# A new order of all engines' steps, and new engines for some of them, in a two-layer cross- and self-attention kernel

## The diff under test

The steps and what they compute stay; the order on every engine and the engines of some steps are found anew. The estimated times change: a hand-over from one engine to another is now TAIL of the giver and HOP of the taker, where it was HOP of the taker alone; TensorE's parts are priced by the columns of their matmuls; a TensorE part that starts after idle time costs COLD more. The scheduler now knows steps of VectorE in SBUF (SHARED) and those of GpSimd as kept from meeting: one that starts while the other engine holds the port waits in the model until that ends, and the wait, times PORT, is taken from its priority. FAVOUR, MOVED and LEAN have new values. `clear_max` goes back from GpSimd to VectorE.

| steps | before | after |
|---|---|---|
| hid_lo on VectorE (the rest of 32 on GpSimd) | 28 | 18 |
| up with the second activation on ScalarE | 4 | 19 |
| wsplit on VectorE | 13 | 11 |
| qflip on VectorE | 11 | 8 |
| sine on VectorE | 3 | 5 |

```diff
 MOVED = {
-    ("base", 0, 1): "dve", ("base", 2, 0): "dve", ("clear_kctx", 0): "pool", ("clear_kctx", 2): "pool",
...
+    ("base", 0, 1): "dve", ("clear_kctx", 0): "pool", ("clear_kctx", 2): "pool", ("clear_vals", 1): "pool",
...
+    ("up", 0, 0, 2): "act", ("up", 0, 0, 3): "act", ("up", 0, 0, 4): "act", ("up", 0, 0, 6): "act",
...
-HOP = {"act": 0.2, "dve": 0.18, "pe": 0.26, "pool": 0.17, "sp": 0.15, "dma": 0.0, "lat": 0.0, None: 0.2}
-OWN_HOP = 0.07
+TAIL = {"act": 0.12, "dve": 0.085, "pe": 0.165, "pool": -0.03, "sp": 0.0, "dma": 0.0, "lat": 0.0}
+HOP = {"act": 0.035, "dve": 0.035, "pe": 0.055, "pool": 0.075, "sp": 0.1, "dma": 0.0, "lat": 0.0, None: 0.06}
+COLD = 0.1
+SHARED = {"csplit", "base", "fbase", "wsplit", "hid", "norm", "rope", "sine", "ropeadd", "lo", "crope", "cadd"}
+PORT = 1.5
-FAVOUR = 5.73
+FAVOUR = 9.53
 LEAN = {
-    ("cflip", (2,)): -50, ("clear_kctx", (0,)): -10, ("clear_keys", (1,)): 20, ("const", "ck0"): 150,
...
+    ("aggr", (1, 0)): 126.2, ("aggr", (1, 1)): -18.3, ("aggr", (2, 0)): 621.4, ("aggr", (2, 1)): 310.7,
...
+def pe_time(step):
+
+    kind = step[0]
+    if kind in PE_TIME:
+        return PE_TIME[kind]
+    if kind == "weigh":
+        return 0.45 if step[3] < key_tiles(step[1]) - 1 else 0.25
+    return sum({60: 0.068, 128: 0.109, 256: 0.118, 384: 0.165, 512: 0.22}[n] for n in columns_of(step)) \
+        + (PE_MASK if kind == "peak" else 0.0)
...
         def hop(e, to):
-            return 0.0 if "lat" in (e, to) else OWN_HOP if e == to else HOP[to]
+            return 0.0 if "lat" in (e, to) else TAIL[e] + HOP[to]
+
+        def port_wait(e, s):
+
+            other = "pool" if e == "dve" and s[0] in SHARED else "dve" if e == "pool" else None
+            return max(0.0, held[other] - now) if other else 0.0
...
-                    can = [(way - (TABLE_LOAD * SWITCH if e == "act" and TABLE.get(s[0], table) != table else 0),
+                    can = [(way - (TABLE_LOAD * SWITCH if e == "act" and TABLE.get(s[0], table) != table else 0)
+                            - PORT * port_wait(e, s),
                             -index[s], s, part)
...
-                    t = price(s, part)
+                    t = price(s, part) + port_wait(e, s) + (COLD if e == "pe" and free[e] < now else 0.0)
...
                     free[e] = now + t
+                    if e == "pool" or e == "dve" and s[0] in SHARED:
+                        held[e] = now + t
```

More of the change, by code:

```diff
@@ L10 @@
 from contextlib import ExitStack
+from functools import cache
 import numpy as np
@@ L131 @@
               "row_q0": 0.36, "ctx_rows": 1.46, "rows_early": 0.73, "rows_late": 2.55, "behind": 0.18}
+PE_TIME = {"cturn": 0.4, "ckeys": 0.87, "cvals": 0.87, "fold": 0.81, "cweigh": 0.89}
+PE_MASK = 0.14
 OTHERS = {
@@ L148 @@
 MOVED = {
-    ("base", 0, 1): "dve", ("base", 2, 0): "dve", ("clear_kctx", 0): "pool", ("clear_kctx", 2): "pool",
[L150 to L173, removed]
-}
-HOP = {"act": 0.2, "dve": 0.18, "pe": 0.26, "pool": 0.17, "sp": 0.15, "dma": 0.0, "lat": 0.0, None: 0.2}
@@ L177 @@
-OWN_HOP = 0.07
+    ("base", 0, 1): "dve", ("clear_kctx", 0): "pool", ("clear_kctx", 2): "pool", ("clear_vals", 1): "pool",
+    ("clear_vals", 2): "pool", ("fbase", 0, 0): "dve", ("fbase", 0, 1): "dve", ("fbase", 2, 1): "dve",
+    ("hid", 0, 0, 0): "dve", ("hid", 0, 0, 1): "dve", ("hid", 0, 0, 3): "dve", ("hid", 0, 0, 4): "dve",
+    ("hid", 0, 0, 5): "dve", ("hid", 0, 0, 6): "dve", ("hid", 0, 1, 0): "dve", ("hid", 0, 1, 1): "dve",
+    ("hid", 0, 1, 2): "dve", ("hid", 0, 1, 3): "dve", ("hid", 0, 1, 4): "dve", ("hid", 2, 0, 0): "dve",
@@ new lines @@
+    ("hid", 2, 0, 1): "dve", ("hid", 2, 0, 3): "dve", ("hid", 2, 1, 1): "dve", ("hid", 2, 1, 3): "dve",
+    ("hid", 2, 1, 4): "dve", ("hid", 2, 1, 7): "dve", ("kflip", 1, 0, 0, 0): "dve", ("kflip", 1, 0, 1, 0): "act",
+    ("kflip", 1, 0, 1, 1): "act", ("kflip", 1, 1, 0, 0): "dve", ("kflip", 1, 1, 0, 1): "act", ("lo", 0, 1, 0): "pool",
+    ("lo", 0, 1, 1): "pool", ("lo", 1, 1, 1): "pool", ("lo", 2, 0, 1): "pool", ("lo", 2, 1, 1): "pool",
+    ("qflip", 0, 0, 0, 0): "dve", ("qflip", 0, 1, 0, 1): "dve", ("qflip", 0, 1, 1, 0): "dve",
@@ new lines @@
+    ("qflip", 0, 1, 1, 1): "dve", ("qflip", 1, 0, 1, 1): "dve", ("qflip", 1, 1, 1, 1): "dve",
+    ("qflip", 2, 0, 1, 0): "dve", ("qflip", 2, 1, 0, 1): "dve", ("rope", 1, 1, 0): "pool", ("rope", 2, 0, 0): "pool",
+    ("rope", 2, 0, 1): "pool", ("ropeadd", 1, 0, 0): "pool", ("ropeadd", 2, 0, 0): "pool", ("sine", 1, 0, 0): "dve",
+    ("sine", 1, 0, 1): "dve", ("sine", 2, 0, 1): "dve", ("sine", 2, 1, 0): "dve", ("sine", 2, 1, 1): "dve",
[4 rows of a table added]
+    ("up", 2, 1, 2): "act", ("up", 2, 1, 3): "act", ("up", 2, 1, 7): "act", ("wsplit", "co1", 0): "dve",
@@ new lines @@
+    ("wsplit", "cq1", 0): "dve", ("wsplit", "w10", 0): "dve", ("wsplit", "w10", 1): "dve",
+    ("wsplit", "w10", 2): "dve", ("wsplit", "w10", 3): "dve", ("wsplit", "w11", 0): "dve",
+    ("wsplit", "w20", 0): "dve", ("wsplit", "w21", 0): "dve", ("wsplit", "w21", 3): "dve",
+    ("wsplit", "wv1", 0): "dve",
+}
+TAIL = {"act": 0.12, "dve": 0.085, "pe": 0.165, "pool": -0.03, "sp": 0.0, "dma": 0.0, "lat": 0.0}
+HOP = {"act": 0.035, "dve": 0.035, "pe": 0.055, "pool": 0.075, "sp": 0.1, "dma": 0.0, "lat": 0.0, None: 0.06}
@@ new lines @@
+    ("aggr", (1, 0)): 126.2, ("aggr", (1, 1)): -18.3, ("aggr", (2, 0)): 621.4, ("aggr", (2, 1)): 310.7,
+    ("aggr", (3, 0)): -200.8, ("base", (0, 0)): 22.9, ("base", (0, 1)): 113.4, ("base", (1, 0)): -109.9,
+    ("base", (1, 1)): 120.3, ("base", (2, 0)): 352.9, ("base", (2, 1)): 843.1, ("cadd", (2,)): 325.6,
+    ("cflip", (0,)): 113.0, ("cflip", (2,)): 1.1, ("ckeys", (0,)): -137.5, ("ckeys", (2,)): 786.1,
+    ("clear_kctx", (0,)): -61.8, ("clear_kctx", (2,)): -124.0, ("clear_keys", (0,)): -351.6,
@@ new lines @@
+    ("clear_split", ()): -4.0, ("clear_vals", (0,)): 64.3, ("clear_vals", (2,)): 1011.5, ("const", "behind"): -1196.8,
+    ("const", "ck0"): 108.8, ("const", "ck1"): -426.3, ("const", "cols"): 8.2, ("const", "ctx"): 1190.7,
+    ("const", "ctx_cos"): -1272.2, ("const", "ctx_rows"): 854.7, ("const", "ctx_sin"): -133.8, ("const", "cv0"): 4.7,
+    ("const", "cv1"): -1215.3, ("const", "ident"): 1404.4, ("const", "rope_cos"): -1853.9,
+    ("const", "rope_sin"): -580.3, ("const", "row_q0"): 2748.7, ("const", "rows_early"): -31.5,
@@ new lines @@
+    ("const", "rows_late"): -2515.2, ("cpeak", (0, 0)): 36.8, ("cpeak", (0, 1)): 965.8, ("cpeak", (2, 0)): -2004.8,
+    ("cpeak", (2, 1)): -388.5, ("crope", (2,)): 3.1, ("cscore", (0, 0)): 947.7, ("cscore", (0, 1)): -363.6,
+    ("cscore", (2, 0)): -31.6, ("cscore", (2, 1)): 205.8, ("csine", (2,)): -186.8, ("csplit", (0,)): 52.1,
+    ("csplit", (2,)): -62.1, ("cturn", ()): -102.7, ("cvals", (0,)): -409.7, ("cvals", (2,)): 58.7,
+    ("cweigh", (0, 0)): 711.0, ("cweigh", (0, 1)): -120.1, ("cweigh", (2, 0)): -2318.7, ("cweigh", (2, 1)): 2.0,
@@ new lines @@
+    ("down", (0, 0)): 28.2, ("down", (0, 1)): 273.0, ("down", (2, 1)): -4.5, ("dscore", (1, 0)): 12.1,
+    ("dscore", (1, 1)): 276.6, ("fbase", (0, 0)): -256.6, ("fbase", (0, 1)): 9.7, ("fbase", (2, 0)): -49.9,
+    ("fbase", (2, 1)): -0.3, ("fetch", (1, 0)): 1849.0, ("fetch", (1, 1)): -338.1, ("fold", "w11"): -2707.7,
+    ("fold", "wk1"): 23.8, ("fold", "wq1"): -375.7, ("fold", "wv1"): -562.3, ("heads", (0, 0)): -42.3,
+    ("heads", (0, 1)): -147.4, ("heads", (1, 0)): -321.8, ("heads", (1, 1)): 249.0, ("heads", (2, 0)): 1427.6,
@@ new lines @@
+    ("heads", (2, 1)): -5.3, ("hi", (0, 0)): 287.2, ("hi", (0, 1)): 20.3, ("hi", (1, 0)): 70.2, ("hi", (1, 1)): 422.0,
+    ("hi", (2, 0)): -6.7, ("hi", (2, 1)): 168.8, ("hid", (0, 0)): 147.0, ("hid", (0, 1)): 739.5,
+    ("hid", (2, 0)): 50.1, ("hid", (2, 1)): -8.4, ("kflip", (1, 0)): 205.7, ("kflip", (1, 1)): 21.4,
+    ("lo", (0, 0)): -6.0, ("lo", (0, 1)): -154.7, ("lo", (1, 0)): 272.2, ("lo", (1, 1)): 723.5, ("lo", (2, 1)): 51.6,
+    ("mask", ()): -3.4, ("maxrow", (1, 0)): -10.5, ("maxrow", (1, 1)): -55.2, ("norm", (1, 0)): -957.8,
@@ new lines @@
+    ("norm", (1, 1)): 234.1, ("norm", (2, 0)): -4.1, ("norm", (2, 1)): 510.3, ("norm", (3, 0)): 41.3,
+    ("norm", (3, 1)): 29.2, ("out", (0, 0)): 482.0, ("out", (0, 1)): 172.5, ("out", (2, 0)): -302.4,
+    ("out", (2, 1)): 82.9, ("peak", (1, 0)): -2.9, ("peak", (1, 1)): -10.3, ("qflip", (0, 0)): -3234.5,
+    ("qflip", (0, 1)): -2461.9, ("qflip", (1, 0)): -660.2, ("qflip", (1, 1)): -11.1, ("qflip", (2, 0)): -495.8,
+    ("qflip", (2, 1)): -299.2, ("rope", (1, 0)): 282.6, ("rope", (1, 1)): 148.0, ("rope", (2, 0)): 68.4,
@@ new lines @@
+    ("rope", (2, 1)): 223.1, ("ropeadd", (1, 0)): -12.6, ("ropeadd", (2, 0)): -222.4, ("ropeadd", (2, 1)): 212.3,
+    ("rows", (0, 0)): 248.5, ("rows", (0, 1)): 0.4, ("rows", (1, 0)): 3014.0, ("rows", (1, 1)): -358.0,
+    ("rows", (2, 0)): 31.0, ("rows", (2, 1)): 364.5, ("rstd", (1, 1)): 0.6, ("rstd", (2, 0)): 339.2,
```

(37 more changed lines are left out.)

## What the kernel has to compute

```python
# layer 0
q, k, v = x @ Wq, ctx @ Wk, ctx @ Wv
x = x + softmax(q k^T / 4) v @ Wo
x = x + gelu(x @ W1) @ W2                       # 256 -> 1024 -> 256
# layer 1
h = ln(x);  q, k, v = h @ sa_wq, h @ sa_wk, h @ sa_wv
x = x + softmax_causal(rope(q) rope(k)^T / 4) v @ sa_wo
q = ln(x) @ ca_wq;  k, v = ctx @ ca_wk, ctx @ ca_wv
x = x + softmax(rope(q) rope(k)^T / 4) v @ ca_wo
out = x + gelu(ln(x) @ fc1) @ fc2
```

## The kernel as it stood

| | us |
|---|---|
| time, median of 3 runs | 212.05 |
| lowest and highest run | 210.19, 212.19 |
| profiled execution: span of the page's core | 207.7 |
| profiled execution: shortest and longest core | 203.9, 207.9 |

### Profiler output for the unedited kernel

How to read it: one execution, slowest core, us unless ns; L and a number is a source line. 1 busy time by engine, 2 the same in 40 slices (tenths; PEclk the granted TensorE clock), 3 DMA queues, 4 the chain that set the end, 5 groups by cost and what they waited for, 6 DMA issues and landing times. The chain is left out here.

```text
span 207.7 us, 4151 instructions; the slowest of 8 cores (203.9 to 207.9 us)
## 1 busy us (share of the span) xinstructions
PE 183.3 (88%) x1572; PEld 158.6 (76%) x1574; DVE 151.6 (73%) x330; ACT 114.2 (55%) x238; POOL 72.3 (35%) x94
## 2 busy tenths in 40 slices
PE   0298999999769996999979999999987999899992
PEld 0187997699669995999948576576676797799992
DVE  0338998778774889997997998815698785677541
ACT  2237668864202615574779944797454846734440
POOL 8015402182923046563363521234471301051000
PEclk9999999999988999699999999999999999999999
DMA  6998716443000000302102000000000000000101
GB/s 116 193 302 240 213 51 190 118 116 90 0 0 0 3 0 2 100 6 52 51 3 73 29 4 1 5 1 0 3 2 0 3 0 3 0 0 3 51 0 51
DMA packets 9426, 10.78 MB, mean 52 GB/s; under 512 B 1376, under 2 KB 8000, under 8 KB 9408
## 3 DMA queue, kind: packets, MB, share of 16 engines
q1 hardware_dynamic: 9408, 10.53, 18.6%
HBM read 9.97 MB, written 0.52 MB: 51 GB/s over the span
## 5 line engine op out<-in xcount | busy, mean ns | idle before, releaser
L1185 ACT ACTIVATE probs<-bank 128x512 f32<-128x512 f32 x56 | 29.7, 601 | 10.1 <-PE bank L814 10.0
L1213 ACT ACTIVATE gelu<-bank,cols 128x256 f32<-128x256 f32 x32 | 15.0, 475 | 27.3 <-PE bank L814 27.1
L1444 DVE TENSOR_REDUCE neg_max<-bank 128x1 f32<-128x384 f32 (+3 forms) x44 | 25.1, 630 | 1.8 <-PE bank L814 1.8
L814 PE MATMUL bank<-down_w_hi,hid_hi 128*128 128x256 f32 x64 | 19.3, 302 | 3.2 <-DVE hid_lo L1479 3.2
L1473 DVE CAST hid_hi<-gelu 128x256 fp32r<-128x256 f32 x28 | 15.0, 536 | 9.7 <-ACT gelu L1213 9.7
L1624 POOL TENSOR_SCALAR_AFFINE_SELECT probs<-probs 128x256 f32<-128x256 f32 (+1 forms) x24 | 12.6, 529 | 22.0 <-ACT probs L1185 21.4
L814 PE MATMUL bank<-down_w_lo,hid_hi 128*128 128x256 f32 x64 | 18.9, 295 | 0.0
L814 PE MATMUL bank<-down_w_hi,hid_lo 128*128 128x256 f32 x64 | 18.7, 293 | 0.0
L814 PE MATMUL bank<-turned_hi,up_w_hi 128*128 128x256 f32 x64 | 18.3, 286 | 0.1
L814 PE MATMUL bank<-turned_hi,up_w_lo 128*128 128x256 f32 x64 | 17.9, 280 | 0.0
L814 PE MATMUL bank<-turned_lo,up_w_hi 128*128 128x256 f32 x64 | 17.9, 280 | 0.0
(11 more groups left out here) (169 smaller groups left out, 534.5 us busy)
## 6 DMA issues: line engine op xcount, KB each, us to landing
stage<-in_w SPq DMA_DIRECT2D x16, 256.0 KB, 3.1
rows_bc<-in_rows SPq DMA_DIRECT2D x1, 896.0 KB, 7.8
stream<-in_x SPq DMA_DIRECT2D x2, 256.0 KB, 5.2
stage<-in_wq SPq DMA_DIRECT2D x2, 256.0 KB, 4.3
ctx_ck<-in_ck SPq DMA_DIRECT2D x2, 256.0 KB, 6.2
ctx_rows<-in_ctx_rows SPq DMA_DIRECT2D x1, 512.0 KB, 8.0
stage<-in_wo SPq DMA_DIRECT2D x2, 256.0 KB, 6.0
ctx_cv<-in_cv SPq DMA_DIRECT2D x2, 256.0 KB, 6.8
```

The costliest lines, as they stand in the source:

```text
L814: return nc.tensor.matmul(out, stationary, moving, start=start, stop=stop, **kw)
L1185: last = nc.scalar.activation(probs[u][:], src[:], ACT.Exp, scale=SCALE)
L1213: last = nc.scalar.activation(into[:], src[:, 0:TH], ACT.Gelu_apprx_tanh, bias=col("b11" if l else "b10", c))
L1444: last = nc.vector.tensor_reduce(neg_max[h][:, i, j:j + n], src[:, 0:n * width].rearrange("p (a k) -> p a k", a=n), AX.X, ALU.max, negate= ...
```

## Timing with the edit

Change in run time: -4.1%.

| | us |
|---|---|
| before, median of 4 runs | 211.26 |
| after, median of 4 runs | 202.2 |
| ratio after to before | 0.9586, 95% interval 0.9537 to 0.9634 |
| profiled execution after: span of the slowest core | 200.0 |

The change makes the kernel 4.1% faster, some 9 us.

A forecast was written before the change was run, and what follows sets the result against it. TensorE's queue, busy 183.3 of 207.7 us, was taken as the bound. Waits of 3.2 and 3.7 plus clock of 1.7 and 1.3 make 9.9 us at most; about a third given back leaves 6.5, so 205.5 us, range 199 to 212.

The forecast's parts named there:

- One term of the sum: TensorE's 3.2 us wait behind hid_lo in the old order, forecast to go because VectorE and GpSimd are kept apart.
- only TensorE's idle time and its low clock: On TensorE's queue: all the change can win, about 24 us idle and the time at the lower clock.
- The transfers, counted as nothing: At the kernel's start: most of the wait, 4.7 us for the context, is transfer latency, with no gain counted.
- The stall behind hid_lo: TensorE's 3.2 us wait, with VectorE's hid_hi cast lasting 4.97 us beside GpSimd's kstack clearing; claimed to go.
- 1.7 us of low clock: Clock loss after the hid_lo stall, granted clock 0.66 over 5 us; claimed to go with the stall.
- a rule that keeps them apart: In the new order: a VectorE step in SBUF is held until a GpSimd step ends, and priority shuns the place.
- 3.7 us of TensorE's waits behind this VectorE subtraction: TensorE's two waits behind key_split, no transfer; 3.7 us counted as gone at most.
- 1.3 us of clock: Clock loss after the key_split waits, granted clock 0.74 over 5 us; counted as gone at most.
- 9.9 us at most: Whole kernel: the most to gain, 3.2 + 3.7 us of TensorE waits and 1.7 + 1.3 us of clock.
- gave back about a third: Allowance for waits of the wholly new order's own, taken from 9.9 us and leaving 6.5 us.
- one stretch of low clock behind each long stall: On TensorE: after each long stall the granted clock was lower, 0.66 and 0.74 over 5 us.
- The forecast's way to a slower kernel: GpSimd's 14 hid_lo pieces late for down products, a stall of 3.2 + 1.7, old ones staying: 217 us; slower 0.13.

## Looking back

### Why the prediction was right, and where its reason was wrong

**The time.** 205.5 us was forecast, in 199 to 212; 202.2 was measured. Direction and range held; the gain was 9 us where 6.5 were forecast. One term of the sum came true for another reason than the one given, which is luck, and the gains that the sum left out are why it fell short.

**What binds.** The forecast said that only TensorE's idle time and its low clock can be won. In the mean over the cores TensorE's waits for other engines fell from 11.0 to 5.1 us and its busy time from 182.7 to 179.3, against a span 8.6 us shorter. About half of the busy time won, 1.7 us, is clock by an estimate from the granted clock of 5 us stretches; the other 1.7 us, with the same 1572 matmul records on both pages, was not foreseen. The transfers, counted as nothing, cost 0.7 us more.

**The stall behind hid_lo.** In the old order TensorE stood 3.2 us behind hid_lo, the rest of a hidden piece, because the VectorE cast ahead of it lasted 4.97 us instead of 0.29 while GpSimd cleared kstack, the tile for the keys. The forecast said that this wait goes, and with it 1.7 us of low clock. The wait went on all eight cores, and this is the main single cause: with only four high halves of the old order written by ScalarE instead of a VectorE cast, and nothing else changed, the kernel took 207.2 us (ratio to the kernel before 0.980, interval 0.969 to 0.991), about half of the whole 4.1%. The clock came with it: one less the mean granted clock, times the span, fell from 3.5 to 1.5 us a core in the mean of all runs of the two, though single executions still had low clock elsewhere.

**The reason given for it was wrong.** The forecast had the stall come from two engines in SBUF at once, and its end from a rule that keeps them apart, so that the term came true is luck. The new order doesn't keep them apart there: GpSimd clears kstack for 6.99 us while VectorE starts five steps whose operands all lie in SBUF, at 0.43 and 0.69 us, their usual length. Of the steps that met the clearing in these runs only the cast could not run beside it: it lasted 4.97 us in the old order and, put back into the new one at that place, 2.84 us, both times until the clearing ended. The Trainium skill, SBUF — State Buffer, Who interferes with whom, says that a VectorE instruction with two SBUF inputs contends with a GpSimd instruction that reads SBUF and not with one that only writes it, while a cast can enter a two-port mode that contends with GpSimd. The traces agree: the subtractions took 0.43 us beside the clearing, which only writes, and 1.4 to 1.5 us beside GpSimd's subtractions, sums and products, which read, and the cast was held by the clearing for its 4.97 and 2.84 us.

**There is a second cure, which the forecast didn't see.** With four casts put back at the clearing, the new order lost nothing: 202.37 us against 202.2. TensorE has query, key and value products of the next layer to do from 68.2 to 71.0 us, and the late hid_lo is in time. In the old order the down products were next in TensorE's queue, and it stood (core 5, start, duration, instruction):

```profile
55.95 0.27 PE L814 MATMUL bank<-turned_hi,up_w_lo 128*128 128x256 f32 x1
...
59.44 0.39 PE L814 MATMUL bank<-down_w_hi,hid_hi 128*128 128x256 f32 x1 [3.21 <-DVE hid_lo L1479]
```

So the new order is robust to the meeting as well as rid of it. Nor is the shift of high halves to ScalarE much of a gain of its own there: with the twelve whose rest VectorE takes back on VectorE casts, one run took 203.26 us, and in a profile of this kernel cores 4 to 7 were about 1 us longer (median 198.6 against 197.5).

**key_split.** The forecast took 3.7 us of TensorE's waits behind this VectorE subtraction and 1.3 us of clock as gone at most. The waits, 4.4 us in the mean over the cores, fell to 1.6, and key_split itself still meets GpSimd in the new order:

```profile
80.86 1.37 POOL L1685 TENSOR_TENSOR stream<-stream,rows_bc 128x512 f32<-128x512 f32 x1 [0.72 <-DVE stream L1566]
81.03 1.48 DVE L1496 TENSOR_TENSOR key_split<-raw,key_split 128x256 f32<-128x256 f32 x1
```

In the old order two attempts to free it did not show a gain. With the sine products of its stage on VectorE the ratio to the kernel before was 0.998; with these, the four high halves on ScalarE, and key_split of the first tile ahead of the second tile's steps it was 0.978, beside 0.980 for the high halves alone. In the first key_split still lasted 1.49 us, in the second the meeting moved to the next tile.

**The terms of the sum.** The forecast had 9.9 us at most and gave back about a third, 3.4 us, for waits of the new order. In the mean over the cores about 8.6 of the 9.9 us came (waits from one profiled execution each): 3.2 behind hid_lo, 2.8 behind key_split and 2.6 of clock (3.5 to 0.9 us over all runs, where 3.0 were forecast). The new order's own costs came out near the third: 1.5 us more behind neg_max, the row maxima (2.0 against 0.5), about 0.5 each behind two steps of ScalarE (max_row and out_t), and 0.7 for transfers. The term that was mis-sized is the gains left out, taken as nothing, which measured about 3.7 us: 1.3 behind turned_lo (the rest of a transposed operand; 1.5 to 0.2), 0.7 behind heads_out (the attention's output), and the 1.7 us of busy time that is not clock. How much of the half of the gain that isn't the cast belongs to which of these was not isolated by a run: it is read from the waits. What the scheduler's new rule does alone, without the new values beside it, was not tried either.

**The price of a long stall in clock.** The forecast put one stretch of low clock behind each long stall. That holds only in part: behind the 3.2 us of hid_lo all eight cores of the profiled execution before had one, but behind the same 2.0 us of neg_max in the new order five of eight.

**GpSimd's later hid_lo.** The forecast's way to a slower kernel was that 14 instead of 4 hid_lo pieces on GpSimd come late for the down products. They take 0.74 us each in the mean and TensorE has no wait behind them in the trace after.

### What to carry to other kernels

When a VectorE step is far longer than its twins, look which GpSimd step lies beside it and what operands both have: here a cast in SBUF was held by a pure write, and a subtraction was not. Give such a cast to ScalarE, or put independent matmuls ahead of those that need its result; either took the same stall off TensorE here. A meeting removed at one step can reappear at the next, so measure the wait on the engine that binds and not the length of the step.

### What was not expected of the hardware

The clearing of kstack is two GpSimd instructions of about 3.5 us in a row, and the cast of the old order (core 5), begun at 53.95 us during the first, didn't get in between: it ended at 58.92 us, after the second had ended at 58.78. Beside two GpSimd subtractions in a row (2.73 us from 83.46 us, same core) a cast begun at 83.70 us ended at 85.06, so there it did get in. Why the two differ is open.
